# Grouped attention: token transposes in the feed-forward's last chunk, differences of transposed tokens, decoder in the first step, split turn

## The chip, the cores and the metric

The kernel runs on one core of a Trainium2 chip. The core has TensorE (PE in the profile, its weight loads PEld), VectorE (DVE), ScalarE (ACT), GpSimd (POOL) and SyncE (SP), which issues the loads. Each engine runs its own instructions in order; they wait for one another through semaphores. The metric is device time in microseconds of one execution; less is better.

## The reference

Four layers follow one another on x of shape (4, 256, 512), each `x = layernorm(x + layer(x))`: multi-head attention with one key and value head and linear position bias, a gated feed-forward (512 to 1792 and back), a grouped attention, and a linear layer whose weight is decoded from a latent. The change concerns the third, what leads into it, and the decoding:

```python
# grouped attention: tokens (SEQ=256, BATCH=1, 512) in the setup, here x of (4, 256, 512):
# the sequence is the 4 of the first axis, the batch the 256
qkv = jnp.einsum('sbh,ph->sbp', tokens, weight_qkv)     # 8 groups, each 4 query heads, 1 key, 1 value, of 128
scores = jnp.einsum('bhsd,bhtd->bhst', q, k) * scale    # causal, over 4 positions
out = jnp.einsum('bhst,bhtd->bhsd', softmax(scores), v)
...
return jnp.einsum('sbe,he->sbh', out, weight_proj)
# linear layer
decoded = w_latent @ dec_w.T + dec_b
w = decoded.reshape(NB, NC, B1, C1).transpose(0, 2, 1, 3).reshape(512, 512)
```

## The kernel before

All of x stays in SBUF as eight tiles of 128 rows and 512 columns; tile 2s + h holds half h (of the 256 batch rows) of sequence position s, which the kernel calls token s. Every matrix operand is split into a high part (a copy by ScalarE) and a low part (the rest, by VectorE or GpSimd), and a product is three matmuls (`product3`, L218): high by high, low by high, high by low.

`feed_forward0` (L805) handles the tiles in two halves of four: first tokens 0 and 1, then tokens 2 and 3. Each half runs over 14 chunks of weights; TensorE does `gate_up` for a chunk and `down` for the one before. Then VectorE normalises the four tiles in two pairs (`norm`, L963), with the power for rstd on GpSimd (L869). At the end of the second half TensorE also runs the decoder's matmuls (L1062), from tiles in `early`, and ScalarE evacuates them (L937) to where the linear layer reads them. The first group's query, key and value weights are loaded and split already there (`GroupWeights`).

`attention1` (L1071) has 16 steps: eight groups for batch half 0 and then eight for half 1. Softmax over scores is taken relative to token 0: keys and values are projected from differences to token 0, so that `x_transposed`, `z_transposed` (token 0) and `d_transposed` (differences, made in place by GpSimd, L1156) come first, each with a high and a low part. The value of token 0 for both halves is made in half 0 and kept. Then each step does on TensorE: keys and values of this step (`keys_values`), three times the transposes of the step before (`transposed`) and queries (`queries`, tokens 3, 2, 1), then the projection of the step before (`output`, tiles 0 to 3) into `ps_y`, which first took the residual: by identity matmuls in half 0 (`first_residuals`, L1448), by four VectorE copies in half 1 (`residual`, L1339). VectorE computes scores as elementwise products and sums (L1289, L1296), the sum of the projection weights (`weight_sum`, L1332, L1335), the softmax, the weighted values (L1346), and the low parts of the transposed outputs (`o_low`, L1300). ScalarE makes high parts, the exponential (L1250) and copies; GpSimd makes the low parts of the step's projection weights and of the next step's other weights (L1161, L145).

Steps 1 to 6 and 9 to 14 are three passes of a loop of two steps; steps 0, 7, 8 and 15 are written out. In step 7 (`next_x=True`) the x and d transposes of half 1 are made between queries and output (L1422, L1440), with their high and low parts. After step 8 VectorE does `norm(0)` on half 0's results and `residual(1)` before it goes on with step 9. SyncE issues loads in order, each behind the low parts that free its buffer; the first it issues in `attention1` is the weights of step 1.

## Time and profile before

| | |
|---|---|
| median of 3 runs | 965.5 us (965.25 to 965.81) |
| profiled execution: its time, its span | 963.52 us, 961.8 us |
| TensorE matmuls, weight loads | 861.1 us (90%), 711.8 us (74%) |
| VectorE, ScalarE, GpSimd | 714.3 us (74%), 427.2 us (44%), 378.2 us (39%) |
| mean granted TensorE clock | 0.966 |

The busy shares are means over all four layers. The feed-forward ends near 491, `attention1` runs from there to about 926, and the linear layer takes the rest. A timeline row gives the start, the duration, the engine, the line, output and inputs, shapes and a count of merged instructions; in brackets stand the idle time before it and who ended that.

### The profile page before, as it was taken

What the parts mean: (1) busy time and instruction counts of PE and PEld (TensorE: products, weight loads), DVE (VectorE), ACT (ScalarE), POOL (GpSimd) and SP (SyncE); (2) the same over time, 40 slices, a digit from 0 to 9 for tenths busy, and PEclk for the clock granted to TensorE, in tenths of its full rate; (3) what the DMA queues carried; (4) which work ended last, traced back from release to release, by engine and by line L of the source; (5) the groups of instructions that cost most, each with busy time, mean ns of one, the idle gap of its engine ahead of it and who ended that gap; (6) DMA issues with size and microseconds to landing.
All of it is one profiled execution on the core that took longest, in us unless ns stands there. A gap on an engine that the chain in (4) does not pass through costs nothing. (4 is left out here: it accounts for less than half of the span.)

```text
span 961.8 us, 14005 instructions
## 1 busy us (share of the span) xinstructions
PE 861.1 (90%) x4848; PEld 711.8 (74%) x4848; DVE 714.3 (74%) x1008; ACT 427.2 (44%) x1078; POOL 378.2 (39%) x264
## 2 busy tenths in 40 slices
PE   4688989885999998999978999999897799999977
PEld 4466767663788886888757888888786688888765
DVE  6978888885654448444455988888868989999856
ACT  3789899892433333333332333333432233343220
POOL 1445354453110000000326665555545565556243
PEclk9999999998999999999979999999899799999989
DMA  7000000000132323332211332232313133331002
GB/s 277 23 23 1 24 0 0 1 1 1 56 112 91 95 95 104 115 110 97 87 66 66 110 111 108 109 109 109 110 44 110 67 111 119 132 119 44 1 11 88
DMA packets 19863, 73.49 MB, mean 76 GB/s; under 512 B 3824, under 2 KB 3824, under 8 KB 15856
## 3 DMA queue, kind: packets, MB, share of 16 engines
q1 hardware_dynamic: 19824, 72.99, 21.8%
q8 instruction: 22, 0.36, 0.1%
q14 instruction: 17, 0.14, 0.1%
HBM read 70.88 MB, written 2.10 MB: 76 GB/s over the span
## 5 line engine op out<-in xcount | busy, mean ns | idle before, releaser
L376 POOL TENSOR_TENSOR a_p<-a_p,a_rinv 128x1024 f32<-128x1024 f32 x64 | 94.6, 1499 | 121.7 <-DVE a_rinv L545 121.7
L145 POOL TENSOR_TENSOR a_wq0l<-a_q_raw,a_wq0h 128x768 fp32r<-128x768 f32 x32 | 63.6, 2000 | 163.6 <-ACT a_wq0h L140 163.6
L416 ACT ACTIVATE a_p<-a_sc,a_nmax 128x256 f32<-128x256 f32 (+1 forms) x256 | 112.9, 450 | 15.9 <-DVE a_nmax L539 13.1
L145 POOL TENSOR_TENSOR a_wq1l<-a_q_raw,a_wq1h 128x768 fp32r<-128x768 f32 x32 | 64.3, 2022 | 79.6 <-ACT a_wq1h L140 79.6
L973 DVE SCALAR_TENSOR_TENSOR f_gated<-f_th,f_ps_g 128x512 f32<-128x512 f32 x28 | 19.2, 687 | 96.6 <-ACT f_th L899 96.6
L1289 DVE TENSOR_TENSOR early<-a_ps_p,early 128x1536 f32<-128x1536 f32 (+2 forms) x48 | 58.6, 1220 | 20.9 <-PE a_ps_p L222 19.2
L899 ACT ACTIVATE f_th<-f_ps_g 128x512 f32<-128x512 f32 x28 | 16.8, 598 | 118.7 <-PE f_ps_u L222 118.7
L702 PE MATMUL a_ps_t<-ident,a_p 128*128 128x128 f32 x384 | 55.6, 282 | 5.1 <-ACT a_pt_k L441 4.4
L1296 DVE TENSOR_REDUCE a_sc<-early 128x12 f32<-128x1536 f32 (+2 forms) x48 | 58.2, 1212 | 0.6
L702 PEld LDWEIGHTS a_ps_t<-ident,a_p 128*128 128x128 f32 x384 | 43.6, 143 | 17.5 <-issue 10.6
L1203 ACT ACTIVATE a_oth<-a_ps_t 128x512 fp32r<-128x512 f32 x46 | 27.7, 601 | 58.2 <-PE a_ps_t L1487 58.2
L416 ACT ACTIVATION_READ_ACCUMULATOR a_p<-a_sc,a_nmax 128x1 f32 x256 | 49.9, 195 | 0.0
L1161 POOL TENSOR_TENSOR a_wp1l<-a_p_raw,a_wp1h 128x512 fp32r<-128x512 f32 x32 | 45.3, 1447 | 9.4 <-ACT a_wp1h L1199 9.4
L869 POOL TENSOR_TENSOR f_ln_rstd<-f_ln_ve,mhalf 128x2 f32<-128x2 f32 x4 | 2.8, 698 | 113.4 <-DVE f_ln_ve L177 113.4
L1233 ACT ACTIVATE early<-a_ps_p 128x512 f32<-128x512 f32 x16 | 9.6, 599 | 82.5 <-PE a_ps_p L222 82.5
L1335 DVE TENSOR_TENSOR a_wsum<-a_wsum,a_p_raw 128x512 f32<-128x512 f32 x32 | 44.0, 1375 | 1.1
L530 DVE TENSOR_TENSOR a_sc<-a_ps_s,a_bias 128x1024 f32<-128x1024 f32 x32 | 39.0, 1219 | 6.0 <-PE a_ps_s L666 4.2
L1346 DVE TENSOR_TENSOR a_o<-early,a_pr 128x1536 f32<-128x1536 f32 x16 | 41.7, 2607 | 0.5
L1161 POOL TENSOR_TENSOR a_wp0l<-a_p_raw,a_wp0h 128x512 fp32r<-128x512 f32 x32 | 41.3, 1318 | 0.0
L220 PE MATMUL a_ps_p<-a_wq1h,a_xh 128*128 128x512 f32 x96 | 40.7, 424 | 0.0
L220 PE MATMUL a_ps_p<-a_wq0h,a_xh 128*128 128x512 f32 x96 | 39.4, 411 | 0.0
L1487 PE MATMUL a_ps_t<-ident,a_o 128*128 128x128 f32 x184 | 28.1, 276 | 12.5 <-DVE a_otl L1300 12.5
(327 smaller groups left out, 2899.6 us busy)
## 6 DMA issues: line engine op xcount, KB each, us to landing
a_q_raw<-wqkv SPq DMA_DIRECT2D x15, 1536.0 KB, 6.3
a_p_raw<-wproj SPq DMA_DIRECT2D x16, 1024.0 KB, 4.8
gu_raw<-ffn SPq DMA_DIRECT2D x28, 512.0 KB, 4.1
early<-ffn SPq DMA_DIRECT2D x28, 256.0 KB, 2.7
a_xs<-hidden SPq DMA_DIRECT2D x4, 512.0 KB, 3.5
x<-hidden SPq DMA_DIRECT2D x1, 2048.0 KB, 13.3
out<-l_y SPq DMA_DIRECT2D x8, 256.0 KB, 2.2
a_q_raw<-wqkv SPq DMA_DIRECT2D x4, 384.0 KB, 3.6
```

What stands on the lines that cost most here:

```text
L145: self.nc.gpsimd.tensor_tensor(self.wq2[e][1][:, kc, :], self.q_raw[:, kc, :], self.wq2[e][0][:, kc, :].bitcast(F32), ALU.subtract).then_i ...
L220: nc.tensor.matmul(out, a[0], b[0], start=first, stop=False, skip_group_check=True)
L376: nc.gpsimd.tensor_tensor(p[:, c % 2, :, :], p[:, c % 2, :, :], spread(rinv[:, c % 2, t, :], 2, p.shape[-1]), ALU.mult).then_inc(done, 1)
L416: last = nc.scalar.activation(p[:, c % 2, j, :], s[:, c % 2, j, :], ACT.Exp, bias=nmax[:, c % 2, j:j + 1], accum_out=rsum[:, c % 2, t, j:j ...
L530: nc.vector.tensor_tensor(sc1[:, c % 2, :, :], ps_s1[:].rearrange("p k (j n) -> p (k j) n", j=2), bias[:, heads, :], ALU.add).then_inc(s1_ ...
L702: last = nc.tensor.transpose(ps_t[:, (c + n) % 2, P * j:P * j + P], src, sh.ident[:])
L1161: nc.gpsimd.tensor_tensor(wp2[e][1][:, j, :], raw, wp2[e][0][:, j, :].bitcast(F32), ALU.subtract).then_inc(wp_lo, 1)
L1289: nc.vector.tensor_tensor(prod[:, 0:s, :, :], spread(ps_p[:, Q_BANK[s], :].rearrange("p (j d) -> p j d", j=QG), 1, s), spread(kv[:, e, 0:s ...
L1296: nc.vector.tensor_reduce(sc[:, s - 1, 1:s + 1, :], prod[:, 0:s, :, :], op=ALU.add, axis=AX).then_inc(sc_sb, 1)
L1335: nc.vector.tensor_tensor(wsum[:], wsum[:], p_raw[:, j, :], ALU.add).then_inc(wsum_sb, 1)
L1346: return nc.vector.tensor_tensor(out, v, spread(pr[:, s0 - 1:T, t, :], 3, DH1), ALU.mult)
L1487: last = nc.tensor.transpose(t_bank(n, s)[:, P * j:P * j + P], o[:, s - 1, j, :], sh.ident[:])
```

## The change

In the feed-forward's last chunk TensorE transposes token 0 (both halves) and token 1 of half 0 around the last `down`, whose tiles now run in the order 0, 2, 1, 3. ScalarE and VectorE make their high and low parts, and the difference of the transposed token 1 to the transposed token 0. Only tiles 0 and 2 of the half (tokens 2 and 3, half 0) are normalised in the feed-forward; tiles 1 and 3 stay in PSUM and are normalised in the attention (`last_norm`), with the power on GpSimd behind the low parts of step 1's weights. The PSUM banks belong to both layers now. The attention transposes tokens 2 and 3 of half 0 and subtracts the transposed token 0 on VectorE; the transposes of differences go, and likewise in step 7. The decoder runs in step 0 behind its first queries, in the banks of `ps_y`; then ScalarE copies the residual there in place of the identity matmuls. Latent and decoder weights have a tile of their own (`latdec`). The load of step 1's weights is issued in the feed-forward, and their parts are made ahead of step 0. In step 7 the z transpose of half 1 goes through `wsum`, and the low parts of the differences move from VectorE to GpSimd. At the turn, VectorE adds token 0's sum to the others in step 9, ScalarE copies the residual of half 1 in step 9, and `norm(0)` follows step 10. Steps 1, 2, 9 and 10 are written out, and the loops have two passes instead of three.

The core of the diff:

```diff
+        self.latdec = sb("latdec", [P, 2 * D])
+        self.lat = self.latdec[:, 0:D].rearrange("p (c b) -> p c b", b=NB)
+        self.dec = self.latdec[:, D:2 * D].rearrange("p (i n j) -> p i n j", i=BL, n=GB)
...
+    def transposed(self, pe, sh, s, half, bank, done):
+        for kc in range(KC):
+            last = self.nc.tensor.transpose(self.bank(bank)[:, P * kc:P * kc + P],
+                                            sh.x[:, 2 * s + half, P * kc:P * kc + P], sh.ident[:])
+        last.then_inc(done, 1)
+
+    def high(self, out, s, src, done):
+        self.nc.scalar.activation(self.part(out[0], s), self.by_chunk(src), ACT.Copy).then_inc(done, 1)
+
+    def low(self, eng, out, s, src, done):
+        eng.tensor_tensor(self.part(out[1], s), self.by_chunk(src), self.part(out[0], s).bitcast(F32),
+                          ALU.subtract).then_inc(done, 1)
...
+            sp.wait_ge(gw.wq_lo, KC)
+            sp.dma_start(gw.q_raw[:], wqkv[1]).then_inc(gw.q_in, 16)
...
+                for i in range(T // 2 - half):
...
+            for which in range(2):
+                act.wait_ge(gw.zt_ps, which + 1)
+                gw.high(gw.z2, which, gw.bank(Z_BANK[which]), gw.zt_hi)
+                if which == 0:
+                    nc.scalar.activation(sh.early[:, 3 * D:4 * D], gw.bank(Z_BANK[0]), ACT.Copy).then_inc(gw.z_sb, 1)
+            act.wait_ge(gw.xt_ps, 1)
+            gw.high(gw.x2, 0, gw.bank(X1_BANK), gw.xt_hi)
+            act.wait_ge(gw.dt_sb, 1)
+            gw.high(gw.d2, 0, sh.early[:, 0:D], gw.dt_hi)
...
+            def first_token():
+                dve.wait_ge(gw.xt_hi, 1)
+                nc.vector.tensor_tensor(sh.early[:, 0:D], gw.bank(X1_BANK), sh.early[:, 3 * D:4 * D],
+                                        ALU.subtract).then_inc(gw.dt_sb, 1)
+                gw.low(nc.vector, gw.x2, 0, gw.bank(X1_BANK), gw.xt_lo)
...
+            for which in range(2):
+                dve.wait_ge(gw.zt_hi, which + 1)
+                if which == 0:
+                    dve.wait_ge(gw.z_sb, 1)
+                gw.low(nc.vector, gw.z2, which, gw.bank(Z_BANK[which]), gw.zt_lo)
+            norm(1, ((0, 2),), first_token)
+            dve.wait_ge(gw.dt_hi, 1)
+            gw.low(nc.vector, gw.d2, 0, sh.early[:, 0:D], gw.dt_lo)
...
+            pe.wait_ge(h_sb, CHUNKS - 1)
+            for which in range(2):
+                gw.transposed(pe, sh, 0, which, Z_BANK[which], gw.zt_ps)
+            down(CHUNKS - 1, 1, (0, 2))
...
+            gw.transposed(pe, sh, 1, 0, X1_BANK, gw.xt_ps)
+            down(CHUNKS - 1, 1, (1, 3))
...
+        X_BANK = ({1: 1, 2: 4, 3: 6}, {1: 1, 2: 0, 3: 2})
+        Z_BANK = (2, 3)
+        z_sb = gw.z_sb
+        X_ORDER = ((1, 2, 3), (3, 2, 1))
+
+        def difference(half, s):
+
+            if half == 0 or s == 1:
+                at = D * (s - 1) * (1 - half)
+                return sh.early[:, at:at + D]
+            return sh.latdec[:, D * (s - 2):D * (s - 1)]
...
-            load_q(1, 1)
...
                 for j in range(QG):
                     p_low(n, e, j)
+                p_low(n, e, QG)
                 if next_x:
+                    for s in range(1, S):
+                        pool.wait_ge(dt_hi, T + s)
+                        gw.low(nc.gpsimd, d2, s - 1, difference(1, s), dt_lo)
                     differences(1)
-                p_low(n, e, QG)
...
+            gw.q_low(pool, 1, 1)
+            pool.wait_ge(last_var, 1)
+            nc.gpsimd.tensor_tensor(tmp["rstd"][:], tmp["ve"][:], sh.mhalf[:].broadcast_to([P, 2]),
+                                    ALU.pow).then_inc(last_rstd, 1)
             differences(0)
...
-                work(first, 0)
+                work(first, 0, half == 1)
+                work(first + 1, 1)
+                work(first + 2, 0)
...
+            def residual(half):
+                act.wait_ge(d_sb, T * half + T)
+                if half == 1:
+                    act.wait_ge(res_sb, T)
+                else:
+                    act.wait_ge(w_sb, BL)
+                for s in range(S):
+                    last = nc.scalar.activation(ps_y[:, s, :], tile(half, s), ACT.Copy)
+                last.then_inc(y_start, 1)
...
+                    if turn and s == 1:
+                        residual(1)
...
+                if isinstance(n, int) and n == 0:
+                    decoded()
                 p_high(n, e, QG)
+                if isinstance(n, int) and n == 0:
+                    residual(0)
...
+                if next_x:
+                    act.wait_ge(z1_ps, 1)
+                    act.wait_ge(wp_lo, PROJ * G1)
+                    nc.scalar.activation(wsum[:], gw.bank(Z_BANK[1]), ACT.Copy).then_inc(z_sb, 1)
+                    x_high(1, X_ORDER[1])
                 act.wait_ge(sh_sb, n + 1)
                 nc.scalar.activation(ex[:], shifted[:], ACT.Exp, scale=SCALE1).then_inc(ex_sb, 1)
                 if next_x:
-                    x_high(1)
-                    d_high(1)
+                    d_high(1, (1, 2, 3))
...
+            d_high(0, (2, 3))
+            x_high(0, (2, 3))
+            for kc in range(KC):
+                gw.q_high(act, 1, 1, kc)
...
+            def token_differences(half, tokens):
+                for s in tokens:
+                    if half == 0:
+                        dve.wait_ge(xt_ps, s)
+                    else:
+                        dve.wait_ge(z_sb, 2)
+                        dve.wait_ge(xt_hi, 2 * T - s + 1)
+                    nc.vector.tensor_tensor(difference(half, s), gw.bank(X_BANK[half][s]),
+                                            wsum[:] if half else sh.early[:, 3 * D:4 * D],
+                                            ALU.subtract).then_inc(dt_sb, 1)
+
+            def d_low(tokens):
+                for s in tokens:
+                    dve.wait_ge(dt_hi, s)
+                    gw.low(nc.vector, d2, s - 1, difference(0, s), dt_lo)
+
+            def last_norm():
+
+                layer_norm_tiles(nc, own, lambda: dve.wait_ge(last_rstd, 1), tmp, [ps_y[:, i, :] for i in (1, 3)],
+                                 [tile(1, s) for s in (2, 3)], last_var, last_sb)
...
+                if turn:
+                    dve.wait_ge(y0_sb, 1)
+                    for s in range(1, S):
+                        add_first(0, s)
...
-                    x_low(1)
+                    token_differences(1, (1, 2, 3))
+                    x_low(1, (2, 1, 3))
...
+            token_differences(0, (2, 3))
+            d_low((2, 3))
+            x_low(0, (2, 3))
+            last_norm()
             for half in range(2):
                 first = G1 * half
                 work(first, 0, half, before=half == 1)
+                work(first + 1, 1, half, turn=half == 1)
+                work(first + 2, 0, half)
...
                 if half == 1:
+                    dve.wait_ge(y_start, 2)
                     norm(0)
-                    residual(1)
...
+            def x_transposed():
+                pe.wait_ge(ot_lo, T * (G1 - 1))
+                gw.transposed(pe, sh, 0, 1, Z_BANK[1], z1_ps)
+                for i, s in enumerate(X_ORDER[1]):
+                    pe.wait_ge(prod_sb, T * (G1 - 1) + i + 1)
+                    gw.transposed(pe, sh, s, 1, X_BANK[1][s], xt_ps)
+
+            def decode():
+                pe.wait_ge(xt_lo, T)
+                pe.wait_ge(last_sb, 2)
+                pe.wait_ge(sh.l_in, 16 * DECODER_LOADS)
...
+                if isinstance(n, int) and n % G1 == 0:
+                    pe.wait_ge(dt_lo, T * half + 2 + i)
+                    if half == 1:
+                        pe.wait_ge(xt_lo, T + 1 + i)
...
+                    if isinstance(n, int) and n == 0 and i == 0:
+                        decode()
                 if next_x:
-                    x_transposed(1)
                     output(n - 1, 1 - e, half_before, (0, 1))
-                    d_transposed(1)
+                    x_transposed()
                     output(n - 1, 1 - e, half_before, (2, 3))
...
-            x_transposed(0)
-            z_transposed()
-            d_transposed(0)
-            first_residuals()
+            for s in (2, 3):
+                gw.transposed(pe, sh, s, 0, X_BANK[0][s], xt_ps)
             for half in range(2):
                 first = G1 * half
-                pe.wait_ge(dt_lo, KC * half + KC)
```

## Rows read from the trace of the kernel before

**Rows 1.** Windows view: start:end, length, busy us (instructions) per engine, PEclk, DMA share, GB/s

```profile
731.00:769.00 38.00, 25.91 (x127) 21.78 (x126) 35.12 (x47) 8.64 (x16) 15.70 (x11) 0.82 0.20 70
...
815.00:838.00 23.00, 23.00 (x126) 19.74 (x125) 21.04 (x24) 8.76 (x16) 14.45 (x10) 1.00 0.31 114
```

**Rows 2.** TensorE's timeline, 481 to 536: start, us, engine, operation, [idle before, releaser]

```profile
481.25 0.50 PE L220 MATMUL f_ps_y<-f_d1h,f_h1h 128*128 128x512 f32 x1 [0.81 <-DVE f_h1l L983]
...
484.19 1.08 PE L1062 MATMUL f_ps_g<-early 128*64 128x256 f32 x8
...
491.76 2.15 PE L1422 MATMUL a_ps_p<-ident,x 128*128 128x128 f32 x9 [3.89 <-PEq L810]
...
501.02 5.04 PE L1448 MATMUL a_ps_y<-x,ident 128*128 128x512 f32 x8
505.50 0.68 PE L220 MATMUL a_ps_p<-a_wq0h,a_dh 128*128 128x256 f32 x1
...
524.49 0.58 PE L220 MATMUL a_ps_p<-a_wq1h,a_dh 128*128 128x256 f32 x1 [4.49 <-DVE early L1289]
...
535.60 0.63 PE L1487 MATMUL a_ps_t<-ident,a_o 128*128 128x128 f32 x4 [0.45 <-DVE a_otl L1300]
```

**Rows 3.** VectorE's timeline, 485 to 524

```profile
485.54 1.53 DVE L180 TENSOR_SCALAR x<-f_ps_y,f_ln_mv,f_ln_rstd 128x512 f32<-128x512 f32 x2 [0.81 <-POOL f_ln_rstd L869]
...
489.70 1.53 DVE L180 TENSOR_SCALAR x<-f_ps_y,f_ln_mv,f_ln_rstd 128x512 f32<-128x512 f32 x2 [0.82 <-POOL f_ln_rstd L869]
...
514.60 1.76 DVE L1289 TENSOR_TENSOR early<-a_ps_p,early 128x1536 f32<-128x1536 f32 x1 [1.70 <-PE a_ps_p L222]
...
519.45 3.86 DVE L1335 TENSOR_TENSOR a_wsum<-a_wsum,a_p_raw 128x512 f32<-128x512 f32 x2
523.23 1.21 DVE L1289 TENSOR_TENSOR early<-a_ps_p,early 128x1024 f32<-128x1024 f32 x1
```

**Rows 4.** Timelines of ScalarE and GpSimd, 485 to 521

```profile
485.41 1.21 ACT L937 ACTIVATE gu_raw<-f_ps_g,decb 128x256 f32<-128x256 f32 x2 [4.94 <-PE f_ps_g L1062]
...
495.44 0.60 ACT L1214 ACTIVATE a_zh<-a_ps_y 128x512 fp32r<-128x512 f32 x1 [0.36 <-PE a_ps_y L1430]
...
512.45 0.86 ACT L140 ACTIVATE a_wq1h<-a_q_raw 128x768 fp32r<-128x768 f32 x1
...
513.38 7.70 POOL L145 TENSOR_TENSOR a_wq1l<-a_q_raw,a_wq1h 128x768 fp32r<-128x768 f32 x4 [15.03 <-ACT a_wq1h L140]
```

**Rows 5.** TensorE's timeline at the end of the first half and in step 9

```profile
690.48 0.55 PE L1422 MATMUL a_ps_p<-ident,x 128*128 128x128 f32 x3 [2.38 <-DVE early L1289]
...
708.03 0.28 PE L220 MATMUL a_ps_p<-a_wq0h,a_dh 128*128 128x256 f32 x1
...
750.65 1.09 PE L1487 MATMUL a_ps_t<-ident,a_o 128*128 128x128 f32 x4 [12.09 <-DVE a_otl L1300]
```

**Rows 6.** Timelines of GpSimd, ScalarE and VectorE, 690 to 800

```profile
690.92 4.95 POOL L1161 TENSOR_TENSOR a_wp1l<-a_p_raw,a_wp1h 128x512 fp32r<-128x512 f32 x4
...
694.75 0.24 ACT L1250 ACTIVATE a_ex<-a_shifted 128x48 f32<-128x48 f32 x1 [4.79 <-DVE a_shifted L1362]
...
697.72 2.24 DVE L1346 TENSOR_TENSOR a_o<-early,a_pr 128x1536 f32<-128x1536 f32 x1
...
715.74 1.76 DVE L1289 TENSOR_TENSOR early<-a_ps_p,early 128x1536 f32<-128x1536 f32 x1 [1.41 <-PE a_ps_p L222]
...
736.48 1.28 DVE L1387 TENSOR_TENSOR x<-a_ps_y,x 128x512 f32<-128x512 f32 x2
...
747.23 2.48 DVE L1339 COPY a_ps_y<-x 128x512 f32<-128x512 f32 x4
...
776.60 1.76 DVE L1289 TENSOR_TENSOR early<-a_ps_p,early 128x1536 f32<-128x1536 f32 x1 [1.58 <-PE a_ps_p L222]
...
799.48 1.76 DVE L1289 TENSOR_TENSOR early<-a_ps_p,early 128x1536 f32<-128x1536 f32 x1 [1.21 <-PE a_ps_p L222]
```

**Rows 7.** The page's DMA issues: out<-in engine operation xcount, KB each, us to landing

```profile
a_q_raw<-wqkv SPq DMA_DIRECT2D x15, 1536.0 KB, 6.3
```

More of the change, by code:

```diff
@@ L991, in _ @@
                 if half == 1:
-                    norm(0)
+                    norm(0, ((0, 1), (2, 3)))
                     residual(1)
@@ L1028, in gate_up, with down @@
                 last.then_inc(gu_ps, 1)
-            def down(n, e):
+            def down(n, e, tiles=range(T)):
                 pe.wait_ge(h_lo, n + 1)
-                for t in range(T):
+                for t in tiles:
                     last = product3(nc, ps_y[:, t, :], [x[:, P * t:P * t + P] for x in h2[e]],
@@ L1229, in values0, with work @@
                                          ACT.Copy).then_inc(v0_hi, 1)
-            def work(n, e, half, before=True, after=True, next_x=False):
+            def work(n, e, half, before=True, after=True, next_x=False, turn=False):
                 act.wait_ge(kv_ps, 2 * n + 1)
@@ L1335, in weight_sum @@
                     nc.vector.tensor_tensor(wsum[:], wsum[:], p_raw[:, j, :], ALU.add).then_inc(wsum_sb, 1)
-            def residual(half):
-                for s in range(S):
-                    last = nc.vector.tensor_copy(ps_y[:, s, :], tile(half, s))
-                last.then_inc(y_start, 1)
             def weighted(out, e, t, s0):
@@ L1346, in weighted, with work @@
                 return nc.vector.tensor_tensor(out, v, spread(pr[:, s0 - 1:T, t, :], 3, DH1), ALU.mult)
-            def work(n, e, half, before=True, next_x=False):
+            def work(n, e, half, before=True, next_x=False, turn=False):
                 values0(n, e, half, n - G1 * half)
@@ L1471, in queries @@
                 s = ORDER[i]
+                if isinstance(n, int) and n % G1 == 0 and i == 0:
+                    pe.wait_ge(xt_lo, T * half + T)
                 if s == 2:
```

204 lines of the change are left out of this document (79 added, 125 removed).

## The prediction

> **What bounds the kernel now.** I read the windows of the grouped attention first, then TensorE's timeline for its gaps, then the other engines around each gap. In a settled step TensorE is busy all the time (23.00 of 23 us) and VectorE 21.04 [rows 1]; in the second half VectorE's first products of two steps in a row start 22.88 us apart (776.60, 799.48) [rows 6]. So TensorE sets the pace, with VectorE close behind: it idles 1.21 of a step of the second half before its first products [rows 6]. The reader should look for three gaps: from the feed-forward's last product to the second step (484.19 to 535.60), with TensorE idle 3.89, then on transposes and identity products, then idle 4.49 [rows 2]; the end of the first half, idle 2.38 and more before step 8 at 708.03; and 12.09 us in step 9 [rows 5], over which the granted clock averages 0.82 [rows 1]. The change touches exactly these. After each long idle TensorE runs at half clock: four transposes take 1.09 us behind the 12.09 us [rows 5] and 0.63 at full speed [rows 2].
>
> Times below stand on the axis of the profiled execution (963.52 us, span 961.8, so 1.7 around it). The median of the three runs, 965.5, is 2.0 above it; I take the saved time off the median.
>
> **Part 1: feed-forward's end and first step.** VectorE ends the feed-forward at 491.23 (489.70 + 1.53); its second pair costs 4.16 (489.70 - 485.54) [rows 3]. That pair moves into the attention. What is added on VectorE is 512-wide operations, 0.64 to 0.69 us each (two adds of that width take 1.28 [rows 6]): two z lows delay the first pair by about 0.4; the first token's difference and low (1.4) fill the 0.81 wait for rstd [rows 3]; the last low adds 0.7. End: 491.23 - 4.16 + 0.4 + 1.4 - 0.8 + 0.7 = 488.8. TensorE's eight transposes go into the 0.81 it idles before its last product [rows 2], four more cost it 0.4; without the decoder (four rows like the one at 484.19, to 487.9 [rows 2]) it is done by 484.6, under that cover. If the cover went, it would be 0.4. The block change took 0.5 (491.23 to 491.76 [rows 2, 3]), so the attention starts at 489.2.
>
> There, two tokens' transposes take 0.9 each (nine in 2.15 [rows 2]). VectorE has two differences, two lows of them, two lows of x: 4.1, with hand-overs ready at 494.7. ScalarE, at 0.60 for 512 wide [rows 4], makes four highs by 493.7 and starts the next step's weight highs. GpSimd follows a first high by 0.93 (513.38 - 512.45) and needs 7.70 for its four lows [rows 4]: 494.6 to 502.3. Only behind these in its queue stands the power that the last two tiles' norm waits for. With 0.81 for that and 1.53 for the normalisation [rows 3] VectorE is free at 504.6, and behind that wait are queued values0 and the first products: 505.0. TensorE's keys start at 492.7 and took with the first queries 9.1 until the products (505.50 to 514.60 [rows 2, 3]); half clock adds between 0 and 3.0 (priced in part 3), so 501.8 to 504.8. The late power decides, narrowly.
>
> From the first products to the second ones took 8.63 (514.60 to 523.23), two adds of the weight sum among it taking 3.86 [rows 3] beside GpSimd's 7.70 [rows 4]. Now GpSimd has only the shorter projection lows there. Bounds: 8.63, and 6.05 if both adds ran at 1.28 a pair [rows 6]; I take 0.9 off, nearer the contended row: 512.7. The decoder's matmuls (3.7 [rows 2]) wait for the last norm, 504.7 to 508.4, and hold up two query blocks, to 513.9; keys of step 1 wait for the second products' end, 513.9, so decoder and products tie. Its eight evacuations, 1.21 per pair [rows 4], and four residual copies, 0.60 each [rows 4], stand ahead of the exponential on ScalarE, which waits for the same later sums. Before, 523.23; now 512.7, **10.5 saved**. Step 1 hangs on VectorE (535.60 waits for it [rows 2]), so all of it arrives. Bounds: products late by 1.3 and no relief in the sum, 8.3; full relief, 511.8 by the tie, 11.4. The identity residuals (5.04 [rows 2]) and x, z and d transposes leave TensorE; they lay inside this stretch and are not counted again. The next weights' load is pulled ahead on SP's queue to about 477, lands in 6.3 [rows 7], is wanted at 493.7.
>
> **Part 2: end of the first half.** Now wsum holds z, so ScalarE waits for GpSimd's fifth low: 690.92 + 4.95 + 1.24 = 697.1 [rows 6]. Then one copy and three highs at 0.60 [rows 4], 699.5, and the exponential queued behind them runs there, not at 694.75 [rows 6]: 4.8 later. VectorE took 2.97 from it to the weighted products (694.75 to 697.72 [rows 6]), of which four 384-wide lows were some 1.9. Differences at 0.64 to 0.69 follow from 700.6: the second ends at 701.9, ScalarE's high at 702.6. GpSimd now makes the lows, two of which the first keys need. Each costs 1.24 alone (4.95/4 [rows 6]) or 1.9 beside VectorE (7.70/4 [rows 4], there 768 wide, so an upper end). The first begins at 702.0, so the second ends at 704.5 to 705.8. Keys start at 704.9 instead of 708.03 [rows 5], 3.1 earlier. But TensorE has no transposes of differences to do and, outputs done at 698.9, idles 6 us: half clock takes back 0 to 3.0, I take 1.9. **Saved 1.2** (bounds 0 to 3.1).
>
> The Trainium skill (SBUF - State Buffer, "A bandwidth-pool intuition that's wrong (but worth ruling out)") says GpSimd and a two-port VectorE operation exclude one another fully. By that the third low would wait for the weighted products. The rows here rather show sharing, 7.70 for four lows that ran beside VectorE's adds [rows 3, 4]; the rival below has the time that the rule gives.
>
> **Part 3: the turn.** Before, products start at 715.74 and, two steps on, at 776.60: 60.86 against 45.76 nominal, 15.1 lost [rows 6]. TensorE's stall is 12.09 of it [rows 5]; the other 3.0 I take as the dearest price of half clock. VectorE spent 13.2 there: 736.48 to 749.7 (747.23 + 2.48), of which residual copies 2.48 and three adds 1.9 [rows 6]. After:
> Step 9: adds stay, 1.9, against 1.2 of slack [rows 6]: products 0.8 late. The residual copies go to ScalarE (4 x 0.60 at most [rows 4]), which waits for the adds (739.4) and has the second o_high queued behind them and two weight highs (0.86 for the wider [rows 4]): done at 743.5 instead of about 739.5. So o_low is at 744.3, and TensorE idles 2.8; step 10 starts 1.7 late, not more since 1.2 is slack.
> Step 11: the norm, 13.2 - 2.48 - 1.9 = 8.8, less 1.2: 7.6 stall, and 3.0 for the clock as before.
> Sum 0.8 + 1.7 + 7.6 + 3.0 = 13.1; before 15.1. The 2.8 idle may lower the clock too: 0 to 3.0. The nearest row, 2.38 idle, is followed by three transposes in 0.55 [rows 5], which is not half clock; I take 1.2, below the middle. **Saved 0.8** (bounds -1.0 to 2.0). The norm stall is moved two steps on, not hidden: VectorE has no room for 8.8.
>
> **Sum.** 10.5 + 1.2 + 0.8 = 12.5. Profiled execution 951.0; median 965.5 - 12.5 = 953.0.
>
> **The rivals.**
> *The turn gives all back.* Half clock three times in full: parts 2 and 3 give 0 and -1.0, so 965.5 - 9.5 = 956.0. For it: every idle of 3.89 or more in these rows is followed by slow work. Against: VectorE, not TensorE, is late in step 9.
> *GpSimd's lows locked out.* The third low would begin only after the weighted multiplications (from about 704.5, some 6 us) and end near 711.7; step 8's last keys then end at 713.4, not 711.2: 2.2 lost, 955.2. That is what the Trainium skill's rule above would give. Against it: 7.70 for four beside VectorE is not a full stop [rows 4].
> *GpSimd's weight lows slower or the sum unrelieved:* part 1 gives 8.3, 955.2.
> *More than forecast:* all upper bounds, 11.4 + 3.1 + 2.0 = 16.5, 949.0.
> *Slower: the weights land late.* Everything in step 0 hangs on the load now issued in the feed-forward, through ScalarE's highs, GpSimd's four lows and the power behind them. Each us of landing after 493.7 moves the products by one; from 506.2 (29 us after issue) the 12.5 are gone, and beyond it the kernel is slower, 969 at 510. For it: one queue, 1.5 MB. Against: 6.3 to land [rows 7]. If the wait were instead satisfied before the overwritten weights were read, the step would not do what it says; its wait on the four lows excludes that.
>
> **How the numbers follow.** Forecast 0.55, turn gives back 0.17, lock-out 0.05, slow lows or sum 0.08, more 0.05, late weights 0.10 (half of that within 0.2%, half slower). 0.2%, 1.9 us, is about what a measurement of this kernel can tell from no change. Faster 0.90, same 0.05, slower 0.05. The range reaches from just under the upper-bound case, 948.5, to 958.5, which covers the give-back joined with part of the slow lows; outside are about 0.12 to 0.15.
>
> **What would show it.** Right: second products near 512.7 with the decoder's matmuls between 504 and 509; the power's start right behind four weight lows; step 8's keys near 705 at half clock; no 12 us gap in step 9 but one of 2 to 3, and one of 7 to 8 in step 11 in front of the second transposes, behind the norm. Wrong: an exponential of step 7 near 695; TensorE at full clock at 705; no stall in step 11; a decoder waiting past 506.

## Result and profile of the changed kernel

The changed kernel takes **954.43 us** (median of 4 runs, 953.33 to 957.8), the kernel before 965.65 beside it (965.25 to 968.54): ratio 0.9877, 95% interval [0.9859, 0.9895]. In a second comparison it takes 954.31 against 967.97, ratio 0.9859 [0.9839, 0.9879]. The forecast was 953.0, 948.5 to 958.5.

The profiled execution of after takes 955.47 (span 953.7, granted clock 0.968), only 8.1 of span less than the one of before. In it 3.45 are lost ahead of what the change aims at: the feed-forward's last chunk begins its down product at 484.70, before at 481.25, and 3.35 of that are there already at the feed-forward's first product. In ten other executions of kernels with the change it begins at 483.3 to 485.7, and the profiled execution of before, 963.52, was itself 2.1 to 4.5 under the medians that this kernel showed later (965.65 to 967.97). What made these starts late is not shown. So I compare stretches, from that first matmul (F) on. D0, D1, ... are the starts of VectorE's first products of steps 0, 1, ...; L is the first matmul of the last part.

| stretch | before | after | after, second execution | saved | forecast |
|---|---|---|---|---|---|
| F to D0 | 33.35 | 22.23 | 22.21 | 11.12 | |
| D0 to D1 | 20.78 | 22.15 | 22.13 | -1.37 | |
| F to D1, part 1 | 54.13 | 44.38 | 44.34 | 9.75 | 10.5 |
| D1 to D7 | 146.33 | 146.33 | 146.27 | 0 | 0 |
| D7 to D8, part 2 | 34.03 | 34.26 | 34.27 | -0.23 | 1.2 |
| D8 to D12, part 3 | 106.60 | 105.81 | 105.81 | 0.79 | 0.8 |
| D12 to D15 | 68.46 | 68.44 | 68.45 | 0 | 0 |
| D15 to L | 36.09 | 34.63 | 34.61 | 1.46 | 0 |
| F to L | 445.64 | 433.85 | 433.75 | 11.79 | 12.5 |

**Part 1**, answering to [rows 2 to 4]. VectorE's timeline of after, selected lines (start, duration, engine, line, operation, output<-input, shape, count, and in brackets the idle time before it with its releaser):

```profile
505.28 1.53 DVE L211 TENSOR_SCALAR x<-banks,a_mv,a_rstd 128x512 f32<-128x512 f32 x2 [6.08 <-POOL a_rstd L1236]
506.93 1.75 DVE L1377 TENSOR_TENSOR early<-banks,early 128x1536 f32<-128x1536 f32 x1
510.38 4.16 DVE L1427 TENSOR_TENSOR a_wsum<-a_p_raw 128x512 f32<-128x512 f32 x1
514.57 1.42 DVE L1430 TENSOR_TENSOR a_wsum<-a_wsum,a_p_raw 128x512 f32<-128x512 f32 x2
515.91 1.22 DVE L1377 TENSOR_TENSOR early<-banks,early 128x1024 f32<-128x1024 f32 x1
...
526.17 2.19 DVE L1473 TENSOR_TENSOR a_o<-a_o,early 128x512 f32<-128x512 f32 x1
```

GpSimd's timeline of after, the same stretch:

```profile
497.34 7.24 POOL L176 TENSOR_TENSOR a_wq1l<-a_q_raw,a_wq1h 128x768 fp32r<-128x768 f32 x4 [8.03 <-ACT a_wq1h L148]
504.51 0.73 POOL L1236 TENSOR_TENSOR a_rstd<-a_ve,mhalf 128x2 f32<-128x2 f32 x1
505.19 3.80 POOL L1208 TENSOR_TENSOR x<-x 128x512 f32<-128x512 f32 x3
508.93 5.06 POOL L1213 TENSOR_TENSOR a_wp0l<-a_p_raw,a_wp0h 128x512 fp32r<-128x512 f32 x4
...
525.42 2.39 POOL L176 TENSOR_TENSOR a_wq0l<-a_q_raw,a_wq0h 128x768 fp32r<-128x768 f32 x1 [7.41 <-ACT a_wq0h L148]
```

TensorE's timeline of after, the same stretch:

```profile
492.23 1.94 PE L162 MATMUL banks<-ident,x 128*128 128x128 f32 x8 [4.04 <-PEq L841]
495.65 0.55 PE L251 MATMUL banks<-a_wq0h,a_dh 128*128 128x256 f32 x1 [1.49 <-DVE a_dl L170]
...
506.91 3.67 PE L1530 MATMUL banks<-latdec 128*64 128x256 f32 x32 [0.31 <-issue]
```

Take 3.45 off each start to put it on the axis of before. The power (504.51, for rstd) stands right behind the four weight lows, the normalisation behind the power, the products behind the normalisation. The decoder's matmuls end at 510.58, and the query products behind them that the second products need end at 513.5. The sum's first addition, 0.68 where nothing disturbs it, runs until 514.54 and the whole sum until 515.99; so here the sum and not the decoder holds the second products. GpSimd's four 768-wide lows, with no VectorE addition beside them, take 7.24, 1.81 each.

**Part 2**, answering to [rows 5, 6]. VectorE, then GpSimd, then TensorE, in after:

```profile
693.27 0.23 DVE L1458 TENSOR_REDUCE a_den<-a_ex 128x12 f32<-128x48 f32 x1 [4.75 <-ACT a_ex L1336]
...
697.51 1.95 DVE L1436 TENSOR_TENSOR a_o<-early,a_pr 128x1536 f32<-128x1536 f32 x1
699.39 4.00 DVE L1436 TENSOR_TENSOR early<-early,a_pr 128x1024 f32<-128x1024 f32 x2
703.31 2.31 DVE L1470 TENSOR_TENSOR a_o<-a_o,early 128x1024 f32<-128x1024 f32 x1
705.65 1.68 DVE L1473 TENSOR_TENSOR a_o<-a_o,early 128x512 f32<-128x512 f32 x1
707.25 1.89 DVE L1421 TENSOR_TENSOR a_v00l<-early,a_v00h 128x128 fp32r<-128x128 f32 x1
709.07 0.68 DVE L1388 TENSOR_TENSOR a_otl<-banks,a_oth 128x512 fp32r<-128x512 f32 x1
709.67 1.74 DVE L1377 TENSOR_TENSOR early<-banks,early 128x1536 f32<-128x1536 f32 x1
```

```profile
695.35 1.28 POOL L170 TENSOR_TENSOR a_dl<-early,a_dh 128x512 fp32r<-128x512 f32 x1 [4.39 <-ACT a_dh L167]
696.58 4.03 POOL L170 TENSOR_TENSOR a_dl<-latdec,a_dh 128x512 fp32r<-128x512 f32 x2
700.57 6.21 POOL L1208 TENSOR_TENSOR x<-x 128x512 f32<-128x512 f32 x3
706.74 2.26 POOL L176 TENSOR_TENSOR a_wq1l<-a_q_raw,a_wq1h 128x768 fp32r<-128x768 f32 x1
```

```profile
698.11 0.55 PE L251 MATMUL banks<-a_wq0h,a_dh 128*128 128x256 f32 x1 [5.22 <-POOL a_dl L170]
...
704.24 0.60 PE L1578 MATMUL banks<-ident,a_o 128*128 128x128 f32 x4
...
709.89 0.63 PE L1578 MATMUL banks<-ident,a_o 128*128 128x128 f32 x4 [2.30 <-DVE a_otl L1388]
```

TensorE is early here: step 8's first transposes come at 704.24, which with the 6.30 by which D7 is earlier (681.71 to 675.41) is 710.54 on the axis of before. There they came 1.8 later:

```profile
712.33 0.60 PE L1487 MATMUL a_ps_t<-ident,a_o 128*128 128x128 f32 x4
```

But in after TensorE then waits 2.30 for VectorE. VectorE's last additions and its v0 low (the low part of token 0's value) take 2.31, 1.68 and 1.89, where the same three took 1.21, 0.69 and 0.29 in before, and each ends no more than its usual time after an instruction of GpSimd has ended. Read the two timelines together: GpSimd's third low ends at 700.61 (696.58 + 4.03), and only then does the second weighted product get on; the first difference follows it (its record starts at 700.57 and is 2.27 long, where the three of step 0 take 1.27 each), then the third weighted product, the second difference (from 702.80), the 1024-wide addition, the third difference (from 704.50), the 512-wide addition, the weight low, the v0 low. **One instruction at a time**, in turns. Operations of VectorE with one operand in PSUM, the banks that TensorE writes to, keep their time beside GpSimd: the first products of step 0 (506.93) take 1.75 beside GpSimd's differences, and 1.74 at 709.67 with GpSimd idle.

The Trainium skill (SBUF — State Buffer, "SBUF: two separate sides") says so: a VectorE instruction with two inputs in SBUF and a GpSimd instruction that reads SBUF lock each other out, and whichever starts first keeps the ports to its end. The trace agrees at each of these rows, from the weighted products to the v0 low: all of VectorE's instructions among them have two inputs in SBUF.

**Part 3**, answering to [rows 1, 5]. Windows of after by step, from D8 to D12 (columns: window, length, busy time and count of PE, PEld, DVE, ACT, POOL, then the granted clock, DMA share, GB/s):

```profile
709.67:733.28 23.61, 23.39 (x128) 20.18 (x129) 22.73 (x28) 7.88 (x15) 14.77 (x8) 1.00 0.32 112
733.28:759.70 26.42, 24.32 (x122) 20.42 (x122) 21.36 (x25) 12.20 (x22) 15.92 (x10) 0.94 0.27 100
759.70:790.27 30.57, 22.82 (x123) 19.28 (x121) 27.68 (x38) 8.75 (x16) 16.04 (x12) 0.95 0.23 86
790.27:815.48 25.21, 24.98 (x128) 21.46 (x128) 22.13 (x25) 8.52 (x16) 15.78 (x9) 0.92 0.30 105
```

TensorE's idle times among them, in the timeline of after:

```profile
738.25 0.63 PE L1578 MATMUL banks<-ident,a_o 128*128 128x128 f32 x4 [2.10 <-DVE a_otl L1388]
...
790.50 1.09 PE L1578 MATMUL banks<-ident,a_o 128*128 128x128 f32 x4 [7.98 <-DVE a_otl L1388]
```

The 12.09 of [rows 5] is now 2.10 and 7.98. Against 22.88 nominal a step, 14.3 are lost over the four; in before it was 15.1.

### The profile page after: what moved, and what is told of

It is laid out like the page before. It is cut to its first block and busy times, and to the rows that moved or that the text cites. A ratio compares the mean times of both kernels' runs of the same rounds, so it can differ in the third digit from the quotient of the medians.

```text
span 953.7 us, 13805 instructions
## 1 busy us (share of the span) xinstructions
PE 856.8 (90%) x4820; PEld 710.7 (75%) x4820; DVE 717.7 (75%) x1003; ACT 432.1 (45%) x1084; POOL 384.5 (40%) x267
## 5 line engine op out<-in xcount | busy, mean ns | idle before, releaser
L1018 DVE SCALAR_TENSOR_TENSOR f_gated<-f_th,banks 128x512 f32<-128x512 f32 x28 | 19.2, 687 | 97.6 <-ACT f_th L932 97.6
L1377 DVE TENSOR_TENSOR early<-banks,early 128x1536 f32<-128x1536 f32 (+2 forms) x48 | 58.5, 1220 | 16.6 <-PE banks L253 14.9
L932 ACT ACTIVATE f_th<-banks 128x512 f32<-128x512 f32 x28 | 16.7, 597 | 119.7 <-PE banks L253 119.7
L1264 ACT ACTIVATE a_oth<-banks 128x512 fp32r<-128x512 f32 x48 | 28.8, 600 | 57.8 <-PE banks L1578 57.7
L1578 PE MATMUL banks<-ident,a_o 128*128 128x128 f32 x192 | 29.5, 277 | 17.0 <-DVE a_otl L1388 15.0
L251 PE MATMUL banks<-f_nh,f_gu0h 128*128 128x512 f32 x112 | 44.1, 394 | 0.0
L253 PE MATMUL banks<-f_nh,f_gu0l 128*128 128x512 f32 x112 | 43.6, 389 | 0.0
L252 PE MATMUL banks<-f_nl,f_gu0h 128*128 128x512 f32 x112 | 43.6, 389 | 0.0
L251 PE MATMUL banks<-f_nh,f_gu1h 128*128 128x512 f32 x112 | 43.6, 389 | 0.0
L252 PE MATMUL banks<-f_nl,f_gu1h 128*128 128x512 f32 x112 | 43.6, 389 | 0.0
```

The costliest lines, as they stand in the source:

```text
L251: nc.tensor.matmul(out, a[0], b[0], start=first, stop=False, skip_group_check=True)
L252: nc.tensor.matmul(out, a[0], b[1], start=False, stop=False, skip_group_check=True)
L253: return nc.tensor.matmul(out, a[1], b[0], start=False, stop=last, skip_group_check=True)
L1377: nc.vector.tensor_tensor(prod[:, 0:s, :, :], spread(ps_p[:, Q_BANK[s], :].rearrange("p (j d) -> p j d", j=QG), 1, s), spread(kv[:, e, 0:s ...
L1578: last = nc.tensor.transpose(t_bank(n, s)[:, P * j:P * j + P], o[:, s - 1, j, :], sh.ident[:])
```

## Experiments

My theory after reading: part 2 is lost because VectorE's additions and GpSimd's instructions run one at a time, and the change moved GpSimd's differences into VectorE's tail. The rival: TensorE's half clock behind its 5.22 idle sets step 8.

**Differences first.** GpSimd makes the differences in its idle time, ahead of the lows:

```
                 if next_x:
+                    differences(1)
                     for s in range(1, S):
                         pool.wait_ge(dt_hi, T + s)
                         gw.low(nc.gpsimd, d2, s - 1, difference(1, s), dt_lo)
-                    differences(1)
```

> The changed kernel with one move on GpSimd in step 7: the three token differences in place (6.21 us in the trace of after) go ahead of the three lows of the transposed differences, into the 4.39 us that GpSimd idles at 690.95, and no longer stand behind them. Measured from the first products of step 7 to those of step 8, which took 34.26 in after and 34.03 in before. Theory A, GpSimd's and VectorE's additions on two SBUF operands run one instruction at a time, and VectorE's late additions (2.31 and 1.68 where 1.21 and 0.69 are usual) and its v0 low (1.89 for 0.28) are what made step 8 late: the differences then stand beside an idle VectorE, the stretch is 31.9 to 33.0, the time some 952.5 where after had 954.4. Theory B, step 8 is late because TensorE's keys run at half clock (698.11 to 702): nothing moves there, 34.0 to 34.3 and 954.4.

D7 to D8 took 32.84, inside theory A's range; 952.6 against 967.21, ratio 0.9857 [0.9839, 0.9874]. VectorE in this kernel:

```profile
701.06 1.21 DVE L1470 TENSOR_TENSOR a_o<-a_o,early 128x1024 f32<-128x1024 f32 x1
702.31 0.69 DVE L1473 TENSOR_TENSOR a_o<-a_o,early 128x512 f32<-128x512 f32 x1
703.77 0.29 DVE L1421 TENSOR_TENSOR a_v00l<-early,a_v00h 128x128 fp32r<-128x128 f32 x1 [0.77 <-ACT a_v00h L1303]
...
706.35 1.76 DVE L1377 TENSOR_TENSOR early<-banks,early 128x1536 f32<-128x1536 f32 x1 [1.40 <-PE banks L253]
```

All three are back at their usual time, though TensorE still idled 5.96 and ran its keys at half clock (granted clock 0.90 from D7 to D8, as in after). Now step 8's products (706.35) wait 1.40 for TensorE: with VectorE's tail out of the way, the rival's half clock is what is left. The 1.4 gained is what part 2 missed of its 1.2 (-0.23).

**An own place for the transposed token.**

```
+        z1 = o[:, 0, :, :].rearrange("p j d -> p (j d)")
...
-                    act.wait_ge(wp_lo, PROJ * G1)
-                    nc.scalar.activation(wsum[:], gw.bank(Z_BANK[1]), ACT.Copy).then_inc(z_sb, 1)
+                    nc.scalar.activation(z1, gw.bank(Z_BANK[1]), ACT.Copy).then_inc(z_sb, 1)
...
+                    dve.wait_ge(dt_sb, 2 * T)
```

> The changed kernel with the transposed first token of step 7 copied into the first token's part of o, which is free there, and no longer into the weight sum's tile. ScalarE's copy then need not wait for GpSimd's fifth low (idle 7.38 for it), and the exponential behind it need not run 4.75 after VectorE asked for it. Theory A (VectorE's tail sets the first products of step 8): the whole tail comes 4.7 earlier, 29.6 instead of 34.26 from the first products of step 7 to those of step 8, and some 950 in all. Theory B (TensorE sets them): its idle of 5.22 and the half clock behind it go, 27.2 and some 947.5. Theory C (the late exponential was hidden behind GpSimd's lows and differences, which come when they came): 33.5 to 34.3.

30.06 from D7 to D8, near theory A's 29.6; 952.68, ratio 0.9849 [0.9831, 0.9867]. From F to L nothing of the 4.2 is left (433.93, after 433.85), because in this kernel the clock fell in other places: step 1 took 26.30, not 24.76, step 8 25.17, not 23.61, the end 36.11, not 34.63, at granted clocks of 0.94, 0.93 and 0.91 where after had 1.00, 1.00 and 0.98. TensorE:

```profile
694.40 0.36 PE L251 MATMUL banks<-a_wq0h,a_dh 128*128 128x256 f32 x1 [1.05 <-POOL a_dl L170]
698.79 0.60 PE L1579 MATMUL banks<-ident,a_o 128*128 128x128 f32 x4
706.16 1.09 PE L1579 MATMUL banks<-ident,a_o 128*128 128x128 f32 x4 [4.00 <-DVE a_otl L1388]
```

The keys run at full clock behind an idle time of 1.05, TensorE is 5.9 earlier than in after (698.79 - 675.87 against 704.24 - 675.41), and now waits 4.00 for VectorE. The collision with the differences (6.18 at 696.87) is still there: the tail of VectorE alone decides.

**The sum early.** `last_power` is the wait and the power that are taken out; `q_low` calls it behind its first low.

```
-            gw.q_low(pool, 1, 1)
-            pool.wait_ge(last_var, 1)
-            nc.gpsimd.tensor_tensor(tmp["rstd"][:], tmp["ve"][:], sh.mhalf[:].broadcast_to([P, 2]),
-                                    ALU.pow).then_inc(last_rstd, 1)
+            gw.q_low(pool, 1, 1, last_power)
...
-                    if i == 0:
+                    if i == 0 and not (isinstance(n, int) and n == 0):
                         weight_sum(n)
...
             last_norm()
+            weight_sum(0)
```

> The changed kernel with two moves in the first step: VectorE adds up the projection weights behind the last normalisation and ahead of the first products, no longer behind them, and GpSimd makes the last norm's power behind its first weight low, no longer behind the fourth. In after the sum's first addition took 4.16 where 0.69 is usual, from 510.38 to 514.54, beside four lows of GpSimd that took 5.06, their usual time, and the second products waited for it. Measured from the first products of step 0 to those of step 1, 22.15 in after and 20.78 in before. Theory A, the blocked addition sets the second products: 19.5 to 20.5, and some 952.3 in all. Theory B, the decoder's matmuls (506.91 to 510.58) and the queries behind them set them as well, a tie: 21.8 to 22.2. In both the first products come at most 0.4 earlier, as TensorE's first queries end at about 506.5.

D0 to D1 took 18.04, 4.1 less than in after and below theory A's range; 950.86, ratio 0.9835 [0.9818, 0.9852]. D0 came no earlier (22.26 after F). VectorE:

```profile
501.77 0.87 DVE L1431 TENSOR_TENSOR a_wsum<-a_p_raw 128x512 f32<-128x512 f32 x1
502.67 4.48 DVE L1434 TENSOR_TENSOR a_wsum<-a_wsum,a_p_raw 128x512 f32<-128x512 f32 x2
...
507.27 1.74 DVE L1381 TENSOR_TENSOR early<-banks,early 128x1536 f32<-128x1536 f32 x1
...
513.50 1.22 DVE L1381 TENSOR_TENSOR early<-banks,early 128x1024 f32<-128x1024 f32 x1 [2.69 <-PE banks L255]
```

The sum is as blocked as ever (4.48 for two), but in time in which VectorE had waited. The second products now wait for TensorE behind the decoder's matmuls, the case that I had called a tie; that they come 2.7 after the first two operations of VectorE, not 5.5, is 2.8 of the gain. The other 1.4 lies behind: the 512-wide addition takes 0.69 again instead of 2.19, as GpSimd's weight low comes 0.09 behind it here (523.99 after 523.90) and has to wait itself (2.30). In after that low came 0.75 ahead of the addition.

**The turn back.** Step 9 as before the change: additions, norm and residual copies on VectorE, one behind the other; the norm's powers on GpSimd move with them, ScalarE copies nothing.

```
                 work(first, 0, half, before=half == 1)
+                if half == 1:
+                    norm(0)
+                    residual(1)
                 work(first + 1, 1, half, turn=half == 1)
                 work(first + 2, 0, half)
-                if half == 1:
-                    dve.wait_ge(y_start, 2)
-                    norm(0)
...
-                if turn:
-                    dve.wait_ge(y0_sb, 1)
-                    for s in range(1, S):
-                        add_first(0, s)
```

> The changed kernel with the turn as it was before: the first half's additions and norm and the second half's residual copies in step 9 on VectorE, one behind the other. Measured from the first products of step 8 to those of step 12: 106.60 in before, 105.81 in after. If the split turn gives 0.8 as forecast, this takes 106.4 to 106.8, with one stall of some 12 in step 9, and some 955.2 in all. If the gain was in the difference of two executions and not in the split, 105.8 or less. If what the split gives is larger and was hidden by a late step 8, 108 or more.

D8 to D12 took 106.10, with 11.70 idle at 746.31; 956.6, ratio 0.9896 [0.9879, 0.9913]. So in the rows the split is worth 0.3 (106.10 - 105.81), not 0.8; and as kernels that have the same turn spread from 105.25 (the early sum) to 107.08 (the own place), it can't be told from nothing. The medians (1.8 apart by the ratios, 0.9896 - 0.9877, the intervals overlapping) contain step 1 at 26.03 and an end at 36.11, outside the turn.

**The copies late.** ScalarE copies behind its third evacuation.

```
-                    if turn and s == 1:
+                    if turn and s == S - 1:
                         residual(1)
```

> The changed kernel with ScalarE's four residual copies of step 9 behind its third evacuation of transposed outputs, no longer behind the first. In after they ran at 733.46, 2.16 long, the second evacuation stood behind them at 736.81, VectorE idled 2.39 for it, TensorE 2.10. Measured from the first products of step 9 to those of step 10: 26.42 in after, 24.83 in the kernel with the early sum, where the granted clock stayed at 1.00. Theory A, the order on ScalarE made the idle time: it goes, and with it the half clock, 22.9 to 23.7, about 952 in all. Theory B, the copies only pass the wait on: TensorE's output products of step 8 wait for them now, idle 1 to 2 in another place, 24.3 to 26.

24.06 from D9 to D10, between the two; 954.59, ratio 0.9881 [0.9864, 0.9898]. From F to L it is 1.4 below after (432.41), as the end took 36.07 here and not 34.63; the median shows nothing of it. The idle time of 2.10 is gone, and TensorE does not wait for the copies; but 1.49 came back at the start of the next step:

```profile
757.92 0.63 PE L1578 MATMUL banks<-ident,a_o 128*128 128x128 f32 x4 [1.49 <-DVE a_otl L1388]
```

VectorE's weighted products (4.00 for two) and its v0 low (1.92) run in turns with GpSimd there. The order on ScalarE made the idle, as theory A says, but VectorE has too little room for all of the gain to arrive.

**The norm in two.** The numbers are the pairs of tiles; on GpSimd alike.

```
-                    norm(0)
+                    norm(0, (0,))
                 with dve.Fori(1, G1 // 2 - 1) as it:
...
+                if half == 1:
+                    norm(0, (1,))
                 work(first + G1 - 1, 1, half, next_x=half == 0)
```

> The changed kernel with the first half's norm in two: one pair of tiles behind step 10 as in after, the other ahead of the last step. In after both stood behind step 10: 30.57 from its products to the next ones, 22.87 nominal, TensorE idle 7.98. Measured from the first products of step 10 to those of step 15, 124.2 in after (759.70 to 883.92) and 124.7 to 125.3 in three other kernels with the same norm. Theory A, each step hides the 1.2 that VectorE idles in it: a stall of 3 to 3.5 in each place in place of 7.98, 122.5 to 123.5 with the half clock behind both. Theory B, a stall of 3 lets the clock fall as one of 8 does, so a second half clock takes it back: 123.8 to 125.

D10 to D15 took 123.55 (26.95, 24.77, 22.88, 22.87, 26.08), 0.7 under after and just above theory A's range; 952.55, ratio 0.9858 [0.9841, 0.9875]. TensorE idles twice in place of once 7.98:

```profile
784.47 1.09 PE L1583 MATMUL banks<-ident,a_o 128*128 128x128 f32 x4 [4.37 <-DVE a_otl L1390]
...
881.07 1.09 PE L1583 MATMUL banks<-ident,a_o 128*128 128x128 f32 x4 [3.66 <-DVE a_otl L1390]
```

The four transposes take 1.09 behind both, so half clock follows both. The price of the second lies outside the stretch: D15 to L took 35.02, in after 34.63. From D10 to L the split is worth 0.3.

**All five.** The five edits above that don't put the turn back, together.

> The changed kernel with all five moves: differences ahead of the lows, an own place for the transposed token, the sum ahead of the first products, the copies behind the third evacuation, the norm in two. If the causes are separate (theory A): products of step 0 to 1 in 18.0; of step 7 to 8 in 26 to 27, as the exponential comes 4.7 earlier and nothing stands in the way of VectorE's additions, after which TensorE, at full clock, sets the products; of step 8 to 15 two to four shorter than in after (174.25); in all 936 to 941. Theory B, part 2 is a tie with something not seen yet: step 7 to 8 in 29 to 30 as with the own place alone, 941 to 944.

948.61, ratio 0.9822 [0.9804, 0.984]. D0 to D1 17.99 and D9 to D10 22.80 came as said, but D7 to D8 took **35.32**, against both theories. GpSimd and TensorE:

```profile
685.78 5.27 POOL L1211 TENSOR_TENSOR x<-x 128x512 f32<-128x512 f32 x3
691.02 2.24 POOL L170 TENSOR_TENSOR a_dl<-early,a_dh 128x512 fp32r<-128x512 f32 x1
```

```profile
695.18 0.55 PE L253 MATMUL banks<-a_wq0h,a_dh 128*128 128x256 f32 x1 [7.45 <-POOL a_dl L170]
```

With the exponential 4.4 earlier, GpSimd has no idle time any more ahead of the lows, so the differences delay what TensorE waits for. Each of the two moves gains alone; together they lose.

**Differences behind step 8's first low**, with the own place.

```
                         gw.low(nc.gpsimd, d2, s - 1, difference(1, s), dt_lo)
-                    differences(1)
...
-                work(first, 0, half == 1)
+                work(first, 0, half == 1, behind_first=(lambda: differences(1)) if half == 1 else None)
```

> The changed kernel with the own place for the transposed token, and GpSimd's three differences neither behind the lows of step 7 nor ahead of them but behind the first weight low of step 8, where VectorE works on operands of which one lies in PSUM. With all five moves, step 7 to 8 had taken 35.32, not 26 to 27: GpSimd had the differences in its queue ahead of the lows (685.78 to 691.02), while the transposed differences were ready from 685.9, and TensorE idled 7.45 for the lows. Theory A, GpSimd's order alone spoilt it: 25.7 to 27 from the first products of step 7 to those of step 8 (34.26 in after, 30.06 with the own place alone), TensorE at full clock there, some 947 in all. Theory B, something else limits that stretch: 29 or more, 950 or more.

26.29 from D7 to D8, 8.0 less than in after; 946.28, ratio 0.9783 [0.9767, 0.9799]. GpSimd, then TensorE, then VectorE:

```profile
690.37 4.04 POOL L170 TENSOR_TENSOR a_dl<-latdec,a_dh 128x512 fp32r<-128x512 f32 x2
...
700.16 3.80 POOL L1211 TENSOR_TENSOR x<-x 128x512 f32<-128x512 f32 x3
```

```profile
691.89 0.35 PE L253 MATMUL banks<-a_wq0h,a_dh 128*128 128x256 f32 x1 [1.02 <-POOL a_dl L170]
```

```profile
696.01 1.21 DVE L1472 TENSOR_TENSOR a_o<-a_o,early 128x1024 f32<-128x1024 f32 x1
697.26 0.69 DVE L1475 TENSOR_TENSOR a_o<-a_o,early 128x512 f32<-128x512 f32 x1
...
699.68 1.76 DVE L1378 TENSOR_TENSOR early<-banks,early 128x1536 f32<-128x1536 f32 x1 [0.92 <-PE banks L255]
```

The three differences take 3.80 beside VectorE operations that read PSUM or one SBUF operand, against 6.21 in after. Now TensorE sets D8.

**The best version.** The early sum, the own place, the differences behind step 8's first low, the late copies, and the norm's pairs on both sides of the last step:

```
+                if half == 1:
+                    dve.wait_ge(y_start, 2)
+                    norm(0, (0,))
                 work(first + G1 - 1, 1, half, next_x=half == 0)
             for s in range(1, S):
                 o_low(STEPS - 1, s)
+            norm(0, (1,))
             norm(1)
```

> The changed kernel with the early sum, the own place, the differences behind step 8's first low, the copies behind the third evacuation, and the first half's norm taken out of step 10's end: one pair of tiles ahead of the last step, the other behind it, ahead of the last norm, where VectorE idled 2.25 and 2.04 in after. If the causes are separate: step 0 to 1 in 18.0, 7 to 8 in 26 to 27, every step from 8 to 14 in 22.8 to 23.4 with no half clock behind a stall, 14 to 15 in 26.1, the end one us longer than in after; in all 932 to 936. If the second pair stands in the way at the end, 2 to 3 more.

**937.14**, ratio 0.9685 [0.9663, 0.9707]: 17 below the changed kernel, and just above the 932 to 936 expected. D7 to D8 26.32; no step from 10 to 14 above 23.7; the last step 26.07; the second pair at the end is hidden (34.07 from D15 to L, after 34.63). Only step 8 took 26.58, where 22.8 to 23.4 was expected: GpSimd's lows, late behind the differences, run in turns with VectorE's sum (4.49 for two additions at 701.70) and its 512-wide addition (2.20 at 718.70), and TensorE idles 2.19 for that at 721.85. Some 3 are still to be had there, an estimate from 26.58 against 23.4.

**After once more.**

> The changed kernel once more, to see which differences between two of its executions are not in the code: the lateness of 3.45 at the feed-forward's last chunk against before, step 1 (24.8 or 26.0 to 26.3), step 9 (24.8 or 26.4), step 11 (24.9 to 26.2), and the end (34.6 or 36.1 from the last step's first products to the last part's first matmul). If these are the clock's own doing behind idle times of about 2 us, some of them are other here than in the first execution; if they belong to the code, all are as in it. The time, 954.4 in the first comparison, 953 to 956.

All the stretches of the table came out within 0.1 of the first execution, steps 9 and 11 and the end too (26.42, 25.23, 34.61). Only the lateness at F is another, 483.57 instead of 484.70. So in these two executions the clock fell in the same places. That it does so in every execution is not shown: the five of this run reach from 951.64, at a mean granted clock of 0.972, to 954.89 at 0.968.

## Why the prediction came out as it did

The total was forecast within 1.5, by steps of which some missed and others made up for it. That closeness is partly luck: of the 11.79 saved from F to L, 1.46 came at the end, in no term of the sum; without it 10.3 stand against 12.5.

- **Part 1, up to the second products: right.** On the axis of before, the attention starts at 488.8 (forecast 489.2), GpSimd's lows run from 493.9 to 501.1 (494.6 to 502.3), the second products start at 512.5 (512.7). One term was off: the lows cost 7.24, not 7.70, so the first products came at 503.5, not 505.0, and the sum behind them took back what this gave (8.98 between the products, not 7.7). The decoder was no tie: the sum ended some 2.5 behind the query products that follow it.
- **"Step 1 hangs on VectorE, so all of it arrives": wrong by 1.0.** Of 10.8, 9.75 reached step 1, since the 512-wide addition that step 1 waits for took 2.19 beside a weight low of GpSimd. In before that low started 0.04 behind the addition (534.01 after 533.97), which took 0.69. The early sum freed both places and gave 4.1.
- **Part 2: the times of ScalarE and TensorE were right, the sum was wrong.** The exponential ran at 699.3 on the axis of before (forecast 699.5), the keys started at 704.4 (704.9) at half clock. The step that failed is "Saved 1.2", read from the keys alone: VectorE's tail stood in no term. The differences in place, which the change puts behind the lows, were not priced at all, and VectorE's additions were taken at their usual time. The measured loss is 0.2; with the differences out of the way 1.2 are gained (32.84 against 34.03), as forecast, and step 8's products wait for TensorE, as its reasoning had it.
- **"The rows here rather show sharing": wrong.** 7.70 for four 768-wide lows was held against 4.95 for four 512-wide ones; the same lows alone take 7.24. What looked like a slower GpSimd was one wait of some 0.5, and VectorE's 3.86 for two additions [rows 3] were waits of the same kind. The rival "lows locked out" had the mechanism, but let all three weighted products pass ahead of the third low; in fact the engines took turns, so the low was in time for TensorE, and the price fell on VectorE.
- **Part 3: the sum came out, partly by luck; the gain of the split hardly.** Step 8 to 9 took 23.61 (22.88 + 0.8 = 23.68), the norm's step 30.57 (30.5). Step 9 to 10, with an idle of 2.10 (2.8), lost 3.54 over 22.88, not the 2.9 that lateness and clock were to cost; the half clock behind the norm cost 2.34 (25.21 - 22.87), not 3.0. The two misses cancel, so the loss of 14.3 in place of 15.1 is what was forecast; but with the turn put back the loss is 14.6, so of the 0.8 at most 0.3 is the split's.
- **"Which is not half clock" [rows 5]: read too early.** In before the granted clock was 1.00 for the three transposes behind the 2.38 idle, 0.64 from 691.10 to 693.00, while TensorE idled again, and 0.50 from 693.00 to 698.00. Behind the 2.10 of after it was 0.89 from 738.20 to 740.00 and 0.50 from 740.00 to 742.00. In both, the transposes right behind the idle time still ran at full clock (0.55 for three, 0.63 for four) and did not show yet that it would fall.
- **The 1.46 at the end** stood in no term: before, TensorE's granted clock falls to 0.50 (911 to 913) behind an idle time of 1.94 ahead of the last outputs; in after it stays at 1.00 (901.6 to 912.2) behind the same 1.94.
- **The weights were not late:** ScalarE's highs at 496.42 follow its evacuations without a wait.

## What to carry over

When work moves between GpSimd and VectorE, list for the new place which VectorE instructions read two SBUF operands, and add up both engines' instructions there as one queue. A term read from the engine that sets the pace is not a sum: walk every engine's tail to the next step's first instruction, above all the one that nothing was changed on. And moves that gain alone have to be placed anew when they are joined: here, two gains of 1.4 and 4.2 made a loss of 1.1, and 8.0 once GpSimd's differences had a third place.

## What was not expected of the hardware

The loser of the ports does not always get the next turn: the first addition of step 0 took 4.16 and 4.15 in two executions of after and 4.13 with the own place, past three lows of GpSimd in a row, 2.90 with the late copies, and 1.65 in kernels whose code up to there is the same. The runs don't tell what decides it.

Whether an idle time of about 2 us is followed by half clock is as fine a matter. Windows of step 9 in the kernel with the early sum, which has after's code there:

```profile
729.53:754.36 24.83, 22.73 (x123) 19.25 (x122) 21.21 (x24) 12.09 (x22) 15.94 (x10) 1.00 0.30 106
```

Full clock and 24.83, where after has 0.94 and 26.42, both behind an idle time of 2.10. Such places (step 1, 9, 11, the end) are 1.3 to 1.6 us each, move with any edit, and make totals of kernels differ by several us that the edit did not earn.
